# A decoder's self-attention: the first row's queries in two halves of heads, the second row's projections moved to free banks and to earlier places

**Profiler page.** One profiled execution on the slowest core, in us unless ns is written; L12 is line 12 of the kernel. 1 busy time (PEld: TensorE's weight loads), 2 busy tenths in 40 slices (PEclk: granted clock), 3 DMA queues, 4 the chain that ended last, 5 costly groups with the idle time before them and its releaser, 6 DMA issues.

```text
span 961.2 us, 17529 instructions
## 1 busy us (share of the span) xinstructions
PE 920.2 (96%) x5488; PEld 792.0 (82%) x5496; DVE 727.1 (76%) x1556; ACT 607.3 (63%) x2229; POOL 561.3 (58%) x591
## 2 busy tenths in 40 slices
PE   6899998888999999999999999999999999999987
PEld 5677776677888888888888888888888888888776
DVE  6788888638777777777777777777777777788985
ACT  4688888537656766575666666656766676565541
POOL 6332233338845865686558557855765686558742
PEclk9899999989999999999999999999999999999999
DMA  5000020037665566566656655765566556654431
GB/s 209 12 13 12 13 88 13 1 115 268 223 218 168 175 199 203 173 189 210 214 163 198 213 168 173 228 213 173 168 213 197 165 172 208 209 173 149 156 124 56
DMA packets 101164, 149.84 MB, mean 156 GB/s; under 512 B 11856, under 2 KB 77392, under 8 KB 98896
## 3 DMA queue, kind: packets, MB, share of 16 engines
q1 hardware_dynamic: 101072, 148.71, 48.6%
HBM read 87.85 MB, written 60.82 MB: 155 GB/s over the span
## 4 chain that ended last, share of the span: by engine, by line
PE 72%; DVE 4%; ACT 2%; POOL 2%; issue 1%; DVEq 0%; POOLq 0%
PE ps_kv L73 18%; PE ps_q L73 17%; PE ps_y L73 17%; PE ps_s L73 9%; PE ps_o L73 9%; ACT ps_s L1120 1%; POOL pT_raw L1039 1%; PE ps_f L73 1%; DVE neg_max L1220 0%; DVE p L1232 0%; DVE p_blocks L1236 0%; DVE kT_lo L1259 0%; DVE f_stats L1295 0%; DVE x L1266 0%; POOL qT_lo L1032 0%
## 5 line engine op out<-in xcount | busy, mean ns | idle before, releaser
L1120 ACT ACTIVATE ps_s<-ps_s,bias,q_rms 128x256 f32<-128x256 f32 x256 | 136.7, 535 | 139.8 <-DVE bias L1224 139.8
L1032 POOL TENSOR_TENSOR qT_lo<-qk_raw,qT_hi 128x512 fp32r<-128x512 f32 x64 | 84.5, 1320 | 202.9 <-ACT qT_hi L1149 202.9
L1039 POOL TENSOR_TENSOR pT_raw<-pT_raw,pT_hi_sb 128x1024 fp32r<-128x1024 f32 x63 | 151.7, 2409 | 5.8 <-ACT pT_hi_sb L1143 5.5
L1137 ACT ACTIVATE q_squares<-ps_q 128x128 bf16<-128x128 f32 x256 | 67.2, 277 | 112.5 <-DVE qk_blocks L1254 112.5
L73 PE MATMUL ps_y<-wo_hi,oT_hi 128*128 128x512 f32 x252 | 100.0, 397 | 4.0 <-DVE oT_lo L1270 4.0
L73 PE MATMUL ps_q<-wq_lo,xT_hi 128*128 128x512 f32 x256 | 101.5, 397 | 0.0
L1236 DVE STREAM_TRANSPOSE p_blocks<-p 128x512 f32<-128x512 f32 x128 | 91.1, 712 | 13.3
L73 PE MATMUL ps_q<-wq_hi,xT_hi 128*128 128x512 f32 x256 | 101.1, 395 | 0.0
L73 PE MATMUL ps_q<-wq_hi,xT_lo 128*128 128x512 f32 x256 | 101.1, 395 | 0.0
L73 PE MATMUL ps_y<-wo_lo,oT_hi 128*128 128x512 f32 x252 | 99.5, 395 | 0.0
L73 PE MATMUL ps_y<-wo_hi,oT_lo 128*128 128x512 f32 x252 | 99.4, 394 | 0.0
(11 more groups left out here) (233 smaller groups left out, 2913.3 us busy)
## 6 DMA issues: line engine op xcount, KB each, us to landing
p_scratch<-p_blocks SPq DMA_DIRECT2D x64, 512.0 KB, 3.0
pT_raw<-p_scratch SPq DMA_DIRECT2D x256, 128.0 KB, 3.0
qk_scratch<-qk_blocks SPq DMA_DIRECT2D x64, 384.0 KB, 3.5
qk_raw<-qk_scratch SPq DMA_DIRECT2D x256, 96.0 KB, 3.0
raw_wq<-in_x_wq SPq DMA_DIRECT2D x8, 1024.0 KB, 7.7
raw_wo<-in_x_wo SPq DMA_DIRECT2D x8, 1024.0 KB, 8.2
raw_wkv<-in_x_wkv SPq DMA_DIRECT2D x8, 512.0 KB, 5.0
ctx_raw<-in_ctxT SPq DMA_DIRECT2D x8, 256.0 KB, 2.6
```

The lines of the kernel that those rows point to most:

```text
L1032: pool.tensor_tensor(qT[1][:].rearrange("p g (i c) -> p g i c", i=4), qk_raw[s % 2][:, :, 0:XG, :].rearrange("p i g c -> p g i c"), f32(qT ...
L1039: pool.tensor_tensor(raw, f32(raw), f32(pT_hi_sb[:].rearrange("p i t x -> p (i t x)")), ALU.subtract).then_inc(pT_lo, 1)
L1120: e = act.activation(scores, scores, ACT.Exp, bias=bias[:, g:g + 1], scale=q_rms[:, s % 4, g:g + 1], accum_out=total[:, g:g + 1])
L1137: i = act.activation(q_squares[:, g, :], ps_q[:, g * XD:(g + 1) * XD], ACT.Square, scale=XD ** -0.5, accum_out=q_mean[:, g:g + 1])
```

**Starting point.**

| | before |
|---|---|
| time, median of 3 runs | 962.37 us (961.47 to 962.55) |
| profiled execution: time, span | 963.0 us, 961.2 us |
| TensorE (PE) busy | 920.2 us, 96% of the span |
| VectorE (DVE) busy | 727.1 us, 76% |
| ScalarE (ACT) busy | 607.3 us, 63% |
| GpSimd (POOL) busy | 561.3 us, 58% |

**Reference program.**

```
x = x + attn(layernorm(x))          # 32 query heads, 8 key heads of 16, rotary, causal
x = x + xattn(layernorm(x), ctx)    # 32 query heads, 8 key heads of 128, q and k RMS-normalised,
                                    # keys and values from ctx and the latents (256 of them)
x = x + layernorm(x) @ W4.T + bias  # 512x512 weight in 4 bits, scaled by groups of 32

def attn(h):
    q, k, v = (h @ Wq.T), (h @ Wk.T), (h @ Wv.T)        # split in heads
    q, k = rope(q), rope(k)
    s = q @ k.T / sqrt(16) + causal
    return (softmax(s) @ v) @ Wo.T
```

**Change tried.** Row 0's queries are rotated, split in high and low parts in two halves of 16 heads, with row 0's keys between the halves on VectorE and GpSimd. Row 0's queries are projected into `ps_pT[0]`, row 1's keys and values into `ps_pT[1]`, row 1's queries into `ps_o`; banks and buffers have waits for it. Row 1's keys and values are projected after eight more transposes right behind row 1's own transposes, before row 0's key tiles; row 1's queries in two halves of the contraction, one before the scores' units 0 and 1, one behind them. ScalarE copies row 1's normalised tile before it takes row 0's queries, copies the keys' tiles before the queries' tiles, and splits the output weight later. The statistics of rows 2 to 7 are split: rows 2 and 3 as before, rows 4 to 7 in the lap of row 0. Row 1's keys are rotated ahead of row 0's first maxima.

```diff
@@ -97,6 +97,7 @@
     TILE = (0, 1, None, 2, 3, None)
+    HALVES = (slice(0, H // 2), slice(H // 2, H))
     with ExitStack() as ctx:
@@ -167,6 +168,10 @@
+        def kv_bank(m):
+            return ps_pT[1] if m == 1 else ps_w
         def total_columns(k):
@@ -238,11 +243,13 @@
-            def rotate_queries(m):
-                pool.wait_ge(q_roped, m + 1)
-                wait(pool, q_lo, m)
-                pool.tensor_tensor(rot[:, 0:H, :], rot_c[:, 0:H, :], rot_s[:, 0:H, :], ALU.add).then_inc(q_rot, 1)
+            def rotate_queries(m, half=None):
+                rows = slice(0, H) if m else HALVES[half]
+                pool.wait_ge(q_roped, m + 2 if m else half + 1)
+                if m:
+                    pool.wait_ge(q_lo, m + 1)
+                pool.tensor_tensor(rot[:, rows, :], rot_c[:, rows, :], rot_s[:, rows, :], ALU.add).then_inc(q_rot, 1)
@@ -275,9 +282,10 @@
-            rotate_queries(0)
+            rotate_queries(0, 0)
             rotate_keys(0)
-            rstd_1(2, slice(2, B))
+            rotate_queries(0, 1)
+            rstd_1(2, slice(2, 4))
@@ -285,8 +293,10 @@
                     if m < B:
-                        pool.wait_ge(q_lo, m + 1)
+                        pool.wait_ge(q_lo, m + 2)
                     context(m - 1)
+                if m == 1:
+                    rstd_1(3, slice(4, B))
                 if m == B:
@@ -299,11 +309,12 @@
-            def queries_high(m):
-                act.wait_ge(q_rot, m + 1)
+            def queries_high(m, half=None):
+                rows = slice(0, H) if m else HALVES[half]
+                act.wait_ge(q_rot, m + 2 if m else half + 1)
                 wait(act, qTu_ps, 2 * m)
                 wait(act, qTt_ps, 2 * m)
-                act.activation(q_stack[:, :, 0:2, :], rot[:, 0:H, :].unsqueeze(2).broadcast_to([P, H, 2, HD]),
+                act.activation(q_stack[:, rows, 0:2, :], rot[:, rows, :].unsqueeze(2).broadcast_to([P, rows.stop - rows.start, 2, HD]),
                                ACT.Copy).then_inc(q_hi, 1)
@@ -352,24 +363,32 @@
                 now, after = 0 <= n < B, n + 1 < B
+                if n == -1:
+                    xn_high(1)
+                    queries_high(0, 0)
+                    queries_high(0, 1)
+                elif after:
+                    queries_high(n + 1)
+                if now:
+                    exps(n, 3)
+                if now and n + 2 < B:
+                    xn_high(n + 2)
+                if now:
+                    exps(n, 4)
+                if n == -1:
+                    key_tiles(0)
                 if after:
-                    queries_high(n + 1)
-                if now:
-                    exps(n, 3)
-                if n + 2 < B:
-                    xn_high(n + 2)
+                    query_tiles(n + 1, 0)
+                if after and now:
+                    key_tiles(n + 1)
+                if now:
+                    exps(n, 5)
+                if after:
+                    query_tiles(n + 1, 1)
                 if n == -1:
...
                     act.activation(wo[0][:], raw_qo[:], ACT.Copy).then_inc(wo_hi, 1)
-                if now:
-                    exps(n, 4)
                 if after:
-                    query_tiles(n + 1, 0)
-                    key_tiles(n + 1)
-                if now:
-                    exps(n, 5)
-                if after:
-                    query_tiles(n + 1, 1)
                     query_tiles(n + 1, 2)
@@ -387,7 +406,7 @@
             def normalised(m):
-                dve.wait_ge(rstd_ok, min(m, 2) + 1)
+                dve.wait_ge(rstd_ok, (1, 2, 3, 3, 4, 4, 4, 4)[m])
                 wait(dve, xnT_ps, m)
@@ -409,21 +428,24 @@
-            def rope_queries(m):
+            def rope_queries(m, half=None):
                 dve.wait_ge(q_ps, m + 1)
-                wait(dve, q_rot, m)
-                rope(ps_u[:], 0, H, 0, q_roped)
+                if m:
+                    dve.wait_ge(q_rot, m + 1)
+                rows = slice(0, H) if m else HALVES[half]
+                source = ps_pT[0] if m == 0 else ps_o if m == 1 else ps_u
+                rope(source[:, rows.start * HD:rows.stop * HD], rows.start, rows.stop, 0, q_roped)
...
                 wait(dve, k_hi, m)
-                rope(ps_w[:, 0:KVH * HD], H, H + KVH, 1, k_roped)
+                rope(kv_bank(m)[:, 0:KVH * HD], H, H + KVH, 1, k_roped)
...
                 wait(dve, pv_ps, 2 * m - 2)
-                rows = ps_w[:, KVH * HD:2 * KVH * HD].rearrange("p (h c r d) -> p h c r d", h=2, c=2, r=2)
+                rows = kv_bank(m)[:, KVH * HD:2 * KVH * HD].rearrange("p (h c r d) -> p h c r d", h=2, c=2, r=2)
                 spread = v_pad[m % 2][:].rearrange("p (h w) -> p h w", h=2)[:, :, 0:P].rearrange("p h (t w) -> p h t w", t=4)
@@ -432,10 +454,11 @@
-            def queries_low(m):
-                dve.wait_ge(q_hi, m + 1)
-                dve.tensor_tensor(q_stack[:, :, 2:4, :], rot[:, 0:H, :].unsqueeze(2).broadcast_to([P, H, 2, HD]),
-                                  f32(q_stack[:, :, 0:2, :]), ALU.subtract).then_inc(q_lo, 1)
+            def queries_low(m, half=None):
+                rows = slice(0, H) if m else HALVES[half]
+                dve.wait_ge(q_hi, m + 2 if m else half + 1)
+                dve.tensor_tensor(q_stack[:, rows, 2:4, :], rot[:, rows, :].unsqueeze(2).broadcast_to([P, rows.stop - rows.start, 2, HD]),
+                                  f32(q_stack[:, rows, 0:2, :]), ALU.subtract).then_inc(q_lo, 1)
@@ -524,11 +547,15 @@
                 now, after, later = 0 <= n < B, n + 1 < B, n + 2 < B
-                if after:
+                if n == -1:
+                    rope_queries(0, 0)
+                    rope_keys(0)
+                    xn_low(1)
+                    pad_values(0)
+                    queries_low(0, 0)
+                    rope_queries(0, 1)
+                elif after:
                     rope_queries(n + 1)
-                if n == -1:
-                    rope_keys(0)
-                    pad_values(0)
                 if now:
@@ -539,15 +566,18 @@
                     maxima(n, 4)
-                if after:
+                if after and now:
                     queries_low(n + 1)
...
                     probs_transposed(n, 2)
-                if later:
+                if later and now:
                     xn_low(n + 2)
...
                     dve.wait_ge(x_in, 16)
-                    statistics(range(2, B))
+                    statistics(range(2, 4))
+                    queries_low(0, 1)
+                if n == 0:
+                    statistics(range(4, B))
                 if after:
@@ -564,11 +594,12 @@
                     cross_weights_high(0)
+                if later:
+                    rope_keys(n + 2)
                 if n == -1:
+                    pad_values(1)
                     maxima(0, 0)
                     maxima(0, 1)
-                if later:
-                    rope_keys(n + 2)
                 if after and now:
@@ -604,6 +635,12 @@
+            def second_row_queries(half):
+                mm = split_matmuls(pe, ps_o[:], [(xnT[0][:, c, :], xnT[1][:, c, :], wq[0][:, c, :], wq[1][:, c, :])
+                                                 for c in (2 * half, 2 * half + 1)], start=half == 0, stop=half == 1)
+                if half:
+                    mm.then_inc(q_ps, 1)
             def project_queries(m):
@@ -615,14 +652,15 @@
                 pe.wait_ge(xn_lo, m + 1)
-                wait(pe, kT0_sb, m)
-                wait(pe, kT1_sb, m)
-                split_matmuls(pe, ps_w[:, 0:2 * KVH * HD],
+                if m != 1:
+                    wait(pe, kT0_sb, m)
+                    wait(pe, kT1_sb, m)
+                split_matmuls(pe, kv_bank(m)[:, 0:2 * KVH * HD],
                               [(xnT[0][:, c, :], xnT[1][:, c, :], wkv[0][:, c, :], wkv[1][:, c, :])
...
             def query_tiles(m, i):
-                pe.wait_ge(q_lo, m + 1)
+                pe.wait_ge(q_lo, m + 2 if m or i > 1 else 1)
                 if i == 1:
@@ -673,6 +711,8 @@
                 wait(pe, pT_sb, UNITS * n + k - 1)
+                if n == 0 and k == 1:
+                    pe.wait_ge(v_ok, 2)
                 for t in range(4):
@@ -684,6 +724,8 @@
                     wait(pe, o_ok, n)
+                    if n == 0:
+                        pe.wait_ge(q_roped, 3)
                 outs = ps_o[:].rearrange("p (g u s) -> p u g s", g=G, u=2)
@@ -754,12 +796,15 @@
                 pe.wait_ge(w_lo, half + 1)
-                mm = split_matmuls(pe, ps_u[:], [(xnT[0][:, c, :], xnT[1][:, c, :], wq[0][:, c, :], wq[1][:, c, :])
-                                                 for c in (2 * half, 2 * half + 1)], start=half == 0, stop=half == 1)
+                mm = split_matmuls(pe, ps_pT[0][:], [(xnT[0][:, c, :], xnT[1][:, c, :], wq[0][:, c, :], wq[1][:, c, :])
```

(20 more changed lines are left out.)

**Predicted.** The prediction took a chain through all engines, not one engine's throughput, to bound the kernel; 4.9 us from the fourth query tile less 0.9 us for moved statistics gave 4.0 us, predicting 958.3 us, range 955.8 to 960.6.

**Effect.** Run time stayed within half a per cent, down by 0.33%.

| | before | after |
|---|---|---|
| time, median of 8 runs each | 962.72 us (961.0 to 964.58) | 959.87 us (957.58 to 960.63) |
| ratio, 95% interval | | 0.9967 [0.9958, 0.9977] |
| profiled execution: time, span | 963.0 us, 961.2 us | 960.47 us, 958.7 us |
| PE, DVE busy | 920.2 us, 727.1 us | 921.4 us, 727.2 us |

The change is faster by 2.85 us (962.72 - 959.87), about 0.3%. TensorE and VectorE are busy for as long as before, within 1.2 us; only waiting goes.

A forecast was written before the change was run, and what follows sets the result against it.

The forecast's parts named there:

- the statistics lay in VectorE's slack and their move only costs: Statistics of the last four rows, some 2.8 us, move into the first row's loop, idle only 1.88 us; costs about 0.9 us.
- the larger gain: First row's fourth query tile, no longer behind projections, is copied at about 28.9 instead of 33.79, a gain of 4.9 us.
- the 28.9: Forecast time in us of ScalarE's copy of the first row's fourth query tile, 33.79 before the change.
- the first exponential at 26.2 us: On ScalarE in the first row: the third query tile holds the first exponential until about 26.2, gaining only 1.2 us.
- the clock stays up: TensorE, first lap: eight extra transposes cut idle stretches to about 1 us or less, so the clock stays at 1.00.
- 0.9 us given back in the first row's lap: Moved statistics, some 2.8 us, exceed VectorE's idle 1.88 us in the first row's loop, costing about 0.9 us.
- 4.9 - 0.9 = 4.0 us: Whole forecast gain: fourth query tile's earlier copy less the moved statistics' cost; later rows and cross attention start earlier by as much.

**Why the number was nearly right and the reason was not.**

**The main cause: four rows' statistics no longer stand in front of the copy of the keys' tile on VectorE.** In the kernel before, VectorE goes through the statistics of six rows from 20.13 us on and copies half of the first row's key tile behind them, at 24.24; the first scores wait for that copy until 24.99. The change leaves two rows there, the copy starts at 20.76 and the scores at 21.54. With nothing but the four rows put back in front of the copy, the changed kernel took 963.70 us, 0.9996 [0.9980, 1.0011] of the kernel before: no gain can be measured. The other way round, the kernel before with those statistics moved, and with transposes whose result nothing reads in TensorE's gaps, took 961.47 us, 0.9981 [0.9970, 0.9991]; with the transposes alone 0.9996 [0.9980, 1.0011], no gain. So without the move nothing that can be measured is left, and with the transposes it makes about two thirds of the whole (1.89 of 2.85 us).

**It did not do it alone.** VectorE's copy also waits for ScalarE's copy of the other half of the tile. That ended at 23.48 us before and at 20.65 after the change, for the key tiles come 1.76 us earlier and ScalarE takes the keys before the queries. With the four rows put back it ended at 21.13, nearly as early, and VectorE still came only at 23.65. In the kernel before, the move alone could have brought the copy 0.76 us sooner at most (24.24 - 23.48), as long as ScalarE's half stays where it was. Neither the move by itself in the kernel before nor ScalarE's order by itself was run, so the last third of the gain is not shared out.

**Wrong: the statistics lay in VectorE's slack and their move only costs.** This is the step of the prediction that failed. It read that VectorE has idle time in that lap, and not what stands behind the statistics in VectorE's fixed order. The sign was in the trace of before: the keys' copy has no idle time ahead of it although its last input had been ready for 0.76 us, so the engine's own earlier work held it, and the scores show 1.90 us of waiting for it.

**Wrong: the larger gain is that the first row's fourth query tile, the last piece of its transposed queries, no longer stands behind the second row's projections.** Its copy on ScalarE did come at 28.76 instead of 33.79 us, where 28.9 was forecast, but not for that. With the three projections put back in front of it, and TensorE as busy in their early places, it was copied at 28.43 and the kernel took 959.28 us, 0.9965 [0.9952, 0.9978] of before, as fast as the change. Once the first scores come early, TensorE has 2.18 us of waiting in front of that tile, and the projections fit in with little loss. Of the 5.36 us by which the copy came sooner in that run (33.79 - 28.43), 3.29 are the earlier first scores (21.70 against 24.99). The other 2.07 are TensorE's shorter time from there to the third scores behind the projections: 5.47 us, with the clock at 1.00 from 22.5 us on, against 7.54, with the clock at 0.50 up to 29 us.

**Luck in the 28.9.** The forecast had the first exponential at 26.2 us, a gain of 1.2; it came at 24.87, a gain of 2.51. The copy was nevertheless not earlier than forecast, because ScalarE then waited 0.99 us for a tile that TensorE made at a fallen clock. Where the clock did not fall, in the run with four rows of the statistics shortened, whose program is the same up to there, the copy came at 27.80.

**Half right: the clock stays up.** It stayed at 1.00 until 26.5 us, where before it fell between 19 and 20 us, within the 4.93 us in which TensorE stood idle. Then it fell twice, which the prediction did not see. Transposes in TensorE's gaps, without the move, kept the clock up only until the first scores: VectorE still held the keys, TensorE waited 2.31 us, and the clock was 0.58 in the next 2 us. With the move added to the same transposes it was 1.00 from 20 to 40 us, and the fourth tile came 2.86 us sooner (30.17 against 33.03): 1.31 from the earlier first scores, and 1.55 from the stretch between them and the third scores (5.47 us against 7.02). So the move pays twice, by the earlier scores and by the clock that no longer falls behind the wait for them. What a clock held through the whole lap would be worth without the move, no run shows.

**Near in size, wrong in what it is made of: 0.9 us given back in the first row's lap.** The profile shows 1.28 us between the fifth and the sixth maxima (5.50 us before, 6.78 after). With the clock at 1.00 the moved statistics cost 0.80 us (6.30 against 5.50), near the 0.9 that was forecast. But the fallen clock alone costs 1.28 (6.78 without statistics, at a mean granted clock of 0.75), and with both it is 6.56 to 6.82, not the 7.58 that the sum would give: the two delays run side by side, on VectorE and through TensorE and ScalarE to the same copy, and the longer one counts. By these numbers, one execution each, taking out only the statistics would give back nothing of the 1.28, and only the clock's fall 0.48 us.

**The sum.** 4.9 - 0.9 = 4.0 us was forecast; the trace has 5.03 at the fourth tile, 4.90 at the first row's fifth maxima, 3.62 at the sixth, 3.51 at the last row's first, 3.11 at the end of the self-attention and 2.5 in the span; the medians differ by 2.85. Where the last 1 us went was not followed; executions of the changed kernel differ by 3.05 us among themselves (957.58 to 960.63).

**Still open: the halves' share.** With the first row's queries in one piece again the first scores came 1.89 us later in the trace (23.43), yet the kernel took 959.96 us, 0.9973 [0.9961, 0.9985] of before, which the measurement can't part from the change's 0.9967 [0.9958, 0.9977].

**What to carry to other kernels.**

An engine with idle time in a stretch has no slack there if the work in question stands in its queue ahead of a copy that others wait for: before calling work free, look at the next instruction behind it, whether it has idle time in front of it, when its last input was ready, and who waits for its result. The time from that last input to its start is what moving the work can bring by itself; more comes only if the input comes earlier too. A gain measured on a bundle of edits is put down to one of them only after that edit alone has been undone; here the part that was booked as a cost carried the gain. And two delays that end at the same instruction need not add: price each with the other one gone.

**What the hardware showed beyond that.**

The clock's fall is not settled by the length of the gap. After the change TensorE is idle for 2.18 us in front of the third scores and the clock is 0.54 in the next 2.5 us; in the run with short statistics, whose program is the same up to there, the idle is 2.18 us too and the clock stays at 1.00. The kernel before has an idle 2.12 us at 35 us and keeps 1.00. The Trainium skill, TensorE: Matmul & The Clock Gate, Part 1, says that the window by which activity is judged runs freely and does not start with the kernel, so that the moment of a change differs from run to run; these traces agree, and no run here shows the mechanism itself.

GpSimd's subtraction for the second row's keys (128x256) took 2.60 us in the kernel before, while VectorE subtracted two SBUF tensors for 2.80 us, and 0.74 us after the change, where all but its last 0.3 us runs beside maxima that VectorE reads from PSUM. The Trainium skill, GPSIMD Engine Reference, 1. Specifications, says that GpSimd shares its SBUF interfaces with VectorE and that instructions of VectorE with two SBUF inputs contend with it; the two numbers agree. It did not lie on the path here: before the change the subtraction ended at 34.46 us, and the transposes that read it start at 38.96.
